# Another order of events in the software pipeline of a two-layer interaction kernel, and one split chunk pair per tile made whole fp32

### What does this kernel compute?

```python
# B=1024 rows, 39 fields, 16 dims; e: one 16-wide row gathered from each of 39 tables
e  = stack([tbl_f[ids[:, f]] for f in range(39)], axis=1)           # (1024, 39, 16)
z0 = einsum('bid,bjd->bdij', e, e).reshape(B, 16, 39 * 39)
cur0 = relu(einsum('bdk,kl->bld', z0, W0))                          # W0 (1521, 128)
next_h, direct0 = split(cur0, 2, axis=1)                            # 64 maps each
z1 = einsum('bid,bjd->bdij', e, next_h).reshape(B, 16, 39 * 64)
cur1 = relu(einsum('bdk,kl->bld', z1, W1))                          # W1 (2496, 128)
z  = sum(concatenate([direct0, cur1], axis=1), axis=-1)             # (1024, 192)
h  = relu(concatenate([z, dense_ctx], axis=1) @ W_top1 + b_top1)    # 208 -> 512
h  = relu(h @ W_top2 + b_top2)                                      # 512 -> 256
y  = h @ W_top3                                                     # 256 -> 1
```

### What was edited?

A tile's list of events has the same length. "W" is gone and a sixth "F" stands in its place, with "H", "T" and the last "V" one place later; the first three tiles get their "H" and "T" one place later as well. "N", the second dense layer, goes from place 13 of the third tile to place 8. The rings zh and zl have one buffer fewer each. VectorE takes the difference of a "0" one event earlier and ahead of the product for a later event. ScalarE does both relus and the rounding of layer 1 first in an event, and the squares and copies after them. With "W" gone, VectorE's `low1` is called no more. At the very start the last "0" and the second "T" change places.

```diff
-TILE_EVENTS = "FVR0F0V0HTVFWFF"
-FIRST_EVENTS = "FFR0F0F0HTFFFFF"
+TILE_EVENTS = "FVR0F0V0FHTVFFF"
+FIRST_EVENTS = "FFR0F0F0FHTFFFF"
 FIRST_TILES = 3
-TOWER_AT = {1: (12, "M"), 2: (13, "N")}
+TOWER_AT = {1: (12, "M"), 2: (8, "N")}
-HEAD_EVENTS = [("T", 0), ("R", 0), ("0", 0), ("0", 0), ("0", 0), ("T", 1)] + [("-", None)] * 3
+HEAD_EVENTS = [("T", 0), ("R", 0), ("0", 0), ("0", 0), ("T", 1), ("0", 0)] + [("-", None)] * 3
-NSPLIT = 9
-NLOW = 8
+NSPLIT = 8
+NLOW = 7
-LOW0_LEAD = 0
 LOW_LEAD = 1
@@ VectorE, slots_of
+                if kind_of(e + LOW_LEAD) == "0":
+                    low0(e + LOW_LEAD, i)
                 if kind_of(e + LOW_LEAD) == "R":
                     low_rest(e + LOW_LEAD, i)
                 if kind_of(e + LOW_LEAD) == "W":
                     low1(e + LOW_LEAD, i)
                 if kind_of(e + MULT_LEAD) in tuple(LAYER1):
                     multiply(e + MULT_LEAD, i)
-                if kind_of(e + LOW0_LEAD) == "0":
-                    low0(e + LOW0_LEAD, i)
@@ ScalarE, slots_of
                 for tile in range(TILES):
                     if last["0", tile] + RELU_LAG == e:
                         relu0(tile, i)
+                    if last["1", tile] + 1 == e:
+                        relu1(tile, i)
+                if kind_of(e + ROUND_LEAD) == "H":
+                    round_last(e + ROUND_LEAD, i)
+                if kind_of(e + ROUND_LEAD) in ("V", "W"):
+                    round_high(e + ROUND_LEAD, i)
                 if kind_of(e + ACT_LEAD) in ("M", "N", "Y"):
                     tower(e + ACT_LEAD, i)
                 if kind_of(e + ACT_LEAD) in tuple(LAYER0):
                     square(e + ACT_LEAD, i)
                 if kind_of(e + ACT_LEAD) == "T":
                     copy_out(e + ACT_LEAD, i)
-                if kind_of(e + ROUND_LEAD) == "H":
-                    round_last(e + ROUND_LEAD, i)
-                if kind_of(e + ROUND_LEAD) in ("V", "W"):
-                    round_high(e + ROUND_LEAD, i)
-                for tile in range(TILES):
-                    if last["1", tile] + 1 == e:
-                        relu1(tile, i)
```

### What did one profiled run look like?

How to read it: one execution, slowest core, us unless ns; L and a number is a source line. 1 busy time by engine, 2 the same in 40 slices (tenths; PEclk the granted TensorE clock), 3 DMA queues, 4 the chain that set the end, 5 groups by cost and what they waited for, 6 DMA issues and landing times.

```text
span 868.1 us, 10163 instructions
## 1 busy us (share of the span) xinstructions
PE 763.8 (88%) x2778; PEld 489.1 (56%) x2778; DVE 640.0 (74%) x602; ACT 474.9 (55%) x655; POOL 556.0 (64%) x435
## 2 busy tenths in 40 slices
PE   1028997999799999999999997999999999999997
PEld 1015544566466666566665664656666665656664
DVE  4017647897489868897689875898689968897694
ACT  0025432665546666666555665556556765666651
POOL 6760763778467886778577865778767885233251
PEclk8558997999989999999999999999999999999999
DMA  6028995997968879889798977988798989788780
GB/s 191 6 56 233 230 226 139 243 233 206 225 182 219 236 186 254 209 233 246 204 236 208 232 205 168 238 228 228 188 258 202 230 202 263 201 244 238 202 226 22
DMA packets 70928, 177.43 MB, mean 204 GB/s; under 512 B 22543, under 2 KB 27919, under 8 KB 70776
## 3 DMA queue, kind: packets, MB, share of 16 engines
q1 hardware_dynamic: 60919, 174.57, 77.6%
q0 software_dynamic: 9984, 2.58, 3.2%
HBM read 174.43 MB, written 2.63 MB: 204 GB/s over the span
## 4 chain that ended last, share of the span: by engine, by line
PE 52%; DVE 14%; issue 13%; POOL 13%; ACT 4%; DMA 3%; ACTq 0%; DVEq 0%; POOLq 0%
PE psum L827 23%; POOL rows L467 10%; PE psum L868 8%; DVE products L552 5%; DVE zl L560 5%; PE psum L836 5%; PE psum L875 4%; PE psum L809 3%; PE psum L843 3%; DMA rows<-tbl_dram,ids_now 3%; DVE maps L581 2%; POOL zl L475 2%; ACT psum L675 2%; PE psum L792 1%; PE psum L784 1%
## 5 line engine op out<-in xcount | busy, mean ns | idle before, releaser
L552 DVE TENSOR_TENSOR products<-products,psum 128x1024 f32<-128x1024 f32 x320 | 378.1, 1215 | 7.5 <-DMA products<-x_dram 2.7
L467 POOL DMA_INDIRECT rows<-tbl_dram,ids_now x312 | 306.9, 984 | 97.2 <-issue 85.7
L827 PE MATMUL psum<-products,w 128*128 128x512 f32 x752 | 354.9, 595 | 2.4 <-DVE products L552 2.4
L475 POOL TENSOR_TENSOR zl<-products,zh 128x1024 fp32r<-128x1024 f32 x87 | 207.4, 2385 | 152.3 <-ACT zh L680 134.8
L827 PEld LDWEIGHTS psum<-products,w 128*128 128x128 f32 x752 | 142.5, 190 | 117.8 <-issue 98.0
L680 ACT CAST zh<-products 128x1024 fp32r<-128x1024 f32 x116 | 121.2, 1045 | 154.3 <-DVE products L552 150.3
L674 ACT ACTIVATE zh<-psum 128x1024 fp32r<-128x1024 f32 (+1 forms) x128 | 117.4, 917 | 114.4 <-PE psum L809 114.4
L809 PE MATMUL psum<-xsel,sel 104*128 104x512 f32 (+1 forms) x224 | 113.0, 576 | 18.5 <-DVE zl L560 15.4
L560 DVE TENSOR_TENSOR zl<-psum,zh 128x1024 fp32r<-128x1024 f32 x96 | 117.2, 1220 | 15.8 <-ACT psum L675 15.6
L675 ACT ACTIVATE psum<-psum 128x1024 f32<-128x1024 f32 (+1 forms) x128 | 116.2, 908 | 0.8
L875 PE MATMUL psum<-zl,w1h 128*128 128x512 f32 x232 | 93.6, 485 | 3.1 <-POOL zl L475 3.1
(11 more groups left out here) (61 smaller groups left out, 615.8 us busy)
## 6 DMA issues: line engine op xcount, KB each, us to landing
products<-x_dram SPq DMA_DIRECT2D x320, 256.0 KB, 5.5
products<-x_dram SPq DMA_DIRECT2D x640, 128.0 KB, 5.8
rows<-tbl_dram,ids_now POOLq DMA_INDIRECT x312
x_dram<-xrows SPq DMA_DIRECT2D x32, 80.0 KB
w<-w_dram SPq DMA_DIRECT2D x1, 1280.0 KB, 9.1
top<-top_dram SPq DMA_DIRECT2D x2, 512.0 KB, 10.3
products<-w0a_dram SPq DMA_DIRECT2D x1, 448.0 KB, 3.2
products<-w0b_dram SPq DMA_DIRECT2D x1, 448.0 KB, 4.0
```

Of the source, the lines that this page charges most:

```text
L467: pool.indirect_dma_start(rows[:, f * DIM:(f + 1) * DIM], None, tables[f], bass.IndirectOffsetOnAxis(ap=ids_now[:, f:f + 1], axis=0)).then ...
L475: pool.tensor_tensor(zl[:, lo(e), :], products[:, prod(e), :], zh[:, half(e), :].bitcast(F32), ALU.subtract).then_inc(low_p, 1)
L552: dve.tensor_tensor(to, to, hid[:, tile % 2:tile % 2 + 1, :].to_broadcast([P, PAIR, COLS]), ALU.mult).then_inc(multiplied, 1)
L827: ins = pe.matmul(acc[tile % 2], w1[:, c + n, :], products[:, prod(e), n * COLS:(n + 1) * COLS], start=(opens(e) and n == 0), stop=(closes ...
```

### How fast was the old version?

| What | Value |
|---|---|
| median of 3 runs (lowest to highest) | 867.4 us (867.36 to 869.91) |
| the profiled execution, its time and its span | 869.91 us, 868.1 us |
| TensorE matmuls busy, all of the span | 763.8 us (88%) |
| VectorE, ScalarE, GpSimd busy | 640.0, 474.9, 556.0 us |
| TensorE busy, 300 to 500 us | 192.62 us of 200, granted clock 1.00 |
| TensorE busy, 600 to 800 us | 192.72 us of 200, granted clock 1.00 |
| TensorE busy, 60 to 140 us | 67.93 us of 80, granted clock 0.88 |
| TensorE busy, 220 to 260 us | 34.15 us of 40, granted clock 0.91 |
| TensorE busy, 520 to 540 us | 15.62 us of 20, granted clock 0.91 |
| the costliest wait of TensorE, once, before the first tile | 43.2 us |

### What did the forecast say?

The prediction took TensorE as the bound: 9 us of added work, less 16 and 7 us of waits, gave -14; with some 2 us lost to ScalarE waits, -12, so 855.5 us, range 844 to 868 us.

### Did it help?

Slower: a run takes 3.3% more time than it did.

| What | Before | After |
|---|---|---|
| median (lowest to highest) | 868.47 us (867.36 to 869.91), 4 runs | 897.92 us (893.72 to 900.41), 4 runs |
| ratio to before | | 1.0333, 95% interval 1.0282 to 1.0385 |
| profiled execution, span | 868.1 us | 892.6 us |
| TensorE matmuls busy | 763.8 us | 773.6 us |
| VectorE, ScalarE, GpSimd busy | 640.0, 474.9, 556.0 us | 608.2, 445.9, 545.2 us |

The kernel takes 29.5 us more, where 12 us less were forecast. The two clocks show that this isn't the throttle: TensorE had more of its full clock after the change than before. The source after is one or two lines shorter above these places. On TensorE line 825 after is 827 before, 834 is 836, 807 is 809, 841 is 843, 866 is 868, 790 is 792 and 800 is 802; on VectorE 559 is 560 and 551 is 552; on ScalarE 673 is 674 and 679 is 680.

The account below looks back on a forecast made before the run.

Parts of the forecast that it names:

- TensorE bounds the kernel in the steady part: From 300 us on TensorE is the bound, busy for 192.62 of 200 us at the full clock.
- A whole fp32 pair costs TensorE 0.30 us more than a split one: On TensorE an "F" pair takes 1.68 us against 1.38 us for "W", +9 us over 29 tiles.
- The waits for the low half before its products go almost wholly: TensorE's 18.0 us of waits at line 843 nearly vanish as VectorE makes the difference first and one event earlier, -16 us.
- Half of the 15.4 us before the fills: TensorE's waits before the fills of line 809 fall by half, -7 us; one 7.9 us wait looked unrelated to VectorE's order.
- A loss of some 2 us: New waits on ScalarE, whose squares now come after the rounding, take back some 2 us of the gain.
- The way to the other side: VectorE stops for squares ahead of its products, waits only change name, longer fp32 pairs stay: 875 us; slower had chance 0.16.

### Why was the prediction wrong?

The main cause first, which the prediction did not see: two orders that are harmless one by one, in the new list of events, close a chain of waits over three engines when they are together. VectorE takes the low half of a layer 0 square (the exact square less its rounded one) ahead of a product of layer 1, so the product waits for ScalarE's square; ScalarE rounds that product ahead of its next square, so the next square waits for VectorE's product; and TensorE stands for that square 27 times, 36.2 us in all. All four cases were run with the new list: with neither new order the kernel took 854.93 us, with VectorE's alone 846.52, with ScalarE's alone 853.82, with both 897.92. With both orders in the old list it took 968.57 us, against 868.03 with neither. That the product's lateness alone is not enough shows in the kernel with VectorE's order alone: VectorE waited the same 2.08 us there, and TensorE did not. (The head's order went with VectorE's in these four, and the earlier relu of layer 1 was in all but the first. Neither makes the loss, as the kernel of 846.52 us has both.)

Point by point:

- TensorE bounds the kernel in the steady part: right for the kernel before, where TensorE idled 3.67 us of a block of four tiles, 96.41 us. After the change the block took 102.03 us, with 7.26 us idle, though VectorE and ScalarE each worked some 4 us less in it (74.99 against 79.21 us, 56.54 against 60.53 us). That neither of them was the bound by its load did not keep their order from costing time.
- A whole fp32 pair costs TensorE 0.30 us more than a split one, +9 us over 29 tiles: right. The tile at the end of a block, in which TensorE did not stand, took 21.87 us before and 22.20 us in the changed kernel with ScalarE's rounding put back behind the squares, so 0.33 us, which is 9.6 us over 29 tiles. The Trainium skill, FP8 and Floating Point Precision, TensorE Precision Notes, says that true fp32 takes four passes through the array. The trace is near to that: 0.43 us for each of the two records of a whole chunk's product, 0.23 us for the one record of an fp32r product, a ratio of 3.7.
- The waits for the low half before its products go almost wholly, -16 us, because VectorE takes it earlier: the size was right, 18.0 us became 1.2 us, and the reason given is not the only one. With the lists of events alone, VectorE's order untouched, no such wait was left either, and the kernel took 854.93 us. With both new orders in the old list none was left, but there TensorE stood 93.4 us for the square, which gives VectorE time. So how much VectorE's order alone would win in the old list is open, and so is which of the list edits does it (no "W", "H" and "T" a place later, "N" moved), as they were not run one by one. With the new list, VectorE's order took away other waits for the low half, 17.8 us before the second dense layer and the fills, of which 1.5 us stayed, and brought 8.4 us.
- Half of the 15.4 us before the fills (the sums that TensorE writes into PSUM for ScalarE to square) goes, -7 us, since one wait of 7.9 us has another reason: the size was too small, as all of it went, and the other reason held for nearly all of it. In the kernel before VectorE had stood three times for gathered rows beside the start, 23.3 us in all, and had made the low half that a fill waited for only after that. TensorE's waits at these three places are 7.9, 3.4 and 3.4 us, 14.7 of the 15.4 us. After the change 4.9 us of VectorE's wait for rows is left and none before the fills; with the lists alone 11.8 us and 7.3 us. Why the rows came in better time is open.
- A loss of some 2 us was taken for new waits on ScalarE, whose squares now come after the rounding. This is the step that failed. The right engine was named, and the term was put at 2 us without a working. It measured 36.2 us as idle time of TensorE's matmuls, 48.0 us as that of its weight loads, and 51.4 us as what the order costs in the time. The rounding is 1.05 us long, but it has to be priced by what it waits for: ScalarE is idle 2.49 us ahead of it, with a filled chunk behind it.
- The way to the other side was put as 875 us, by VectorE stopping for the squares ahead of its products. That is one half of the chain, and alone it costs nothing, as the 846.52 us show. The prediction weighed each order alone, and gave slower a chance of 0.16.

The terms that could be won came to more than the forecast: with the rounding put back the rest of the change brings 21.5 us (868.03 less 846.52), where 12 were forecast with a 2 us loss in it. Of the 21.5 us, 13.1 came with the lists alone.

### What carries over to other kernels?

When two engines hand work back and forth and each takes its instructions in order, list for every wait what stands behind it in that engine, and follow the list across the engines: an edit that puts an instruction with a late input ahead of one whose input is ready can cost the wait of the first, not only its length. Two such edits on two engines have to be judged together, since either may be free and the pair dear: here the second of the two cost 6% (897.92 against 846.52 us). Place instructions by when their inputs come, not by how soon their output is wanted, and after a change of the event list look again at which instructions share an event.

### What was not expected of the hardware?

- The granted clock did not order the times. The four timed runs and the profiled one after the change had a mean granted clock of 0.991 to 0.996, but for one of 0.964, and that one took 895.55 us, while those at 0.992 and 0.991 took 900.3 and 900.41 us. Before the change it did not either: 867.71 us at 0.990 and 867.46 us at 0.965. What parts 894 from 900 us is open.
- A wait costs TensorE more than its idle time in the matmul rows. At one wait for the rounded square the matmuls show 1.38 us of idle, and the weight loads 1.82 us, since the load, which begins 0.23 us ahead of its matmul when nothing is waited for, has to wait as well and here begins together with it. From the last fill's load to the next load it was 2.01 us, and 0.23 us in the kernel with the rounding put back behind the squares. Over the kernel that is 48.0 us against 36.2 us for these waits.
